# Query-block loops of three GAT layers written out in full instead of looped, on four engines

## The edit

The four hardware loops of the factored path become Python loops, so every block is emitted as instructions of its own, with constant addresses and constant semaphore counts. The helper `hold`, a wait followed by an increment of an otherwise unused semaphore, keeps that increment only where the count comes from a register. The helper is also used outside the loops, so constant waits of the other stages lose their increment too. The general path keeps its loops.

```diff
@@ hold
             engine.wait_ge(semaphore, count)
-            engine.sem_inc(idle, 1)
+            if not isinstance(count, int):
+                engine.sem_inc(idle, 1)
@@ block.sync, factored
-                with sp.Fori(0, BLOCKS_G - 1) as q:
+                for q in range(BLOCKS_G - 1):
@@ block.tensor, factored
-                with pe.Fori(1, BLOCKS_G // 2) as qq:
+                for qq in range(1, BLOCKS_G // 2):
@@ block.scalar, factored
-                with act.Fori(0, BLOCKS_G - 2) as last:
+                for last in range(BLOCKS_G - 2):
@@ block.vector, factored
-                with dve.Fori(1, BLOCKS_G - 1) as q:
+                for q in range(1, BLOCKS_G - 1):
```

## What the kernel has to compute

```python
def gat(h, adj, W, a):                       # layers 1, 2, 3
    Wh = h @ W
    e = leaky_relu((Wh @ a[:128])[:, None] + (Wh @ a[128:])[None, :], 0.2)
    attention = softmax(where(adj > 0, e, -9e15), axis=1)
    return attention @ Wh                    # layer 2: elu of it

h = relu(layernorm(x)); x = x + dot_attention(h, ...)
for W, a in layers:
    h = relu(layernorm(x)); x = x + gat(h, adj, W, a)
```

## The kernel as it stood

| | before |
|---|---|
| median of 3 runs | 2741.07 us (2739.78 to 2743.4) |
| the profiled execution | 2740.76 us, span 2739.0 us |
| mean granted TensorE clock | 0.986 of full speed |
| PE busy | 2617.4 us, 96% |
| DVE busy | 2189.9 us, 80% |
| ACT busy | 757.3 us, 28% |
| PE ps L487 in the chain that ended last | 57% of the span |

### Its profile

How to read it: one execution, slowest core, us unless ns; L and a number is a source line. 1 busy time by engine, 2 the same in 40 slices (tenths; PEclk the granted TensorE clock), 3 DMA queues, 4 the chain that set the end, 5 groups by cost and what they waited for, 6 DMA issues and landing times.

```text
span 2739.0 us, 53181 instructions
## 1 busy us (share of the span) xinstructions
PE 2617.4 (96%) x21506; PEld 2575.7 (94%) x21506; DVE 2189.9 (80%) x3080; ACT 757.3 (28%) x987; POOL 666.8 (24%) x379
## 2 busy tenths in 40 slices
PE   4799999999999998999999979999999989999998
PEld 2699999999999997999999969999999879999998
DVE  6988888888888876888888858888888778887887
ACT  5565556665556653000000010111010110000000
POOL 0377667777667760000000000000000000000000
PEclk8999999999999999999999989999999989999999
DMA  6866766666666610222222212222222212222222
GB/s 251 300 222 202 219 197 199 218 219 202 220 196 198 211 63 19 70 71 72 69 71 69 72 50 70 70 70 70 70 70 70 70 53 70 70 71 77 80 70 81
DMA packets 69659, 329.72 MB, mean 120 GB/s; under 512 B 6320, under 2 KB 7216, under 8 KB 68784
## 3 DMA queue, kind: packets, MB, share of 16 engines
q1 hardware_dynamic: 69424, 326.26, 36.4%
HBM read 279.84 MB, written 46.40 MB: 119 GB/s over the span
## 4 chain that ended last, share of the span: by engine, by line
PE 91%; DVE 4%; issue 2%; POOL 2%; ACT 1%; DMA 1%; DVEq 0%; SPq 0%; POOLq 0%; ACTq 0%
PE ps L487 57%; PE ps L428 18%; PE ps L401 4%; PE ps L400 4%; PE ps L402 4%; POOL arena L337 2%; PE ps L361 1%; PE ps L364 1%; DVE arena L804 1%; PE ps L351 1%; DMA stage<-adj_dram 0%; DVE stats L733 0%; PE ps L419 0%; ACT arena L593 0%; DVE arena L924 0%
## 5 line engine op out<-in xcount | busy, mean ns | idle before, releaser
L924 DVE SCALAR_TENSOR_TENSOR arena<-arena,T,key_hi 128x768 f32<-128x768 uint8 (+1 forms) x1152 | 1144.0, 1016 | 271.7 <-PE ps L487 266.9
L487 PEld LDWEIGHTS ps<-U,arena 128*128 128x128 f32 x9216 | 1035.5, 192 | 21.3 <-issue 11.8
L487 PE MATMUL ps<-U,arena 128*128 128x129 f32 x9216 | 1037.5, 276 | 18.1 <-DVE arena L924 18.1
L337 POOL TENSOR_TENSOR arena<-arena,max_all 128x768 f32<-128x768 f32 x360 | 644.5, 1842 | 332.7 <-ACT max_all L616 332.7
L428 PE MATMUL ps<-U,arena 128*128 128x129 f32 x4608 | 572.8, 275 | 2.0 <-ACT arena L626 2.0
L428 PEld LDWEIGHTS ps<-U,arena 128*128 128x128 f32 x4608 | 563.9, 191 | 2.5 <-issue 1.7
L487 PEld LDWEIGHTS ps<-stage,arena 128*128 128x128 f32 x4608 | 518.6, 192 | 14.7 <-issue 8.6
L487 PE MATMUL ps<-stage,arena 128*128 128x129 f32 x4608 | 519.8, 276 | 12.2 <-DVE arena L924 12.2
L804 DVE SCALAR_TENSOR_TENSOR arena<-stage,ps 128x768 f32<-128x768 uint8 x384 | 365.9, 953 | 153.2 <-PE ps L402 152.0
L815 DVE TENSOR_TENSOR ps<-ps,arena 128x768 f32<-128x768 f32 x352 | 340.2, 966 | 12.1
L609 ACT ACTIVATE stage<-stage 128x1536 uint8<-128x1536 int32 x192 | 282.5, 1472 | 218.8 <-DVE arena L804 191.7
(11 more groups left out here) (102 smaller groups left out, 794.8 us busy)
## 6 DMA issues: line engine op xcount, KB each, us to landing
stage<-adj_dram SPq DMA_DIRECT2D x192, 768.0 KB, 5.0
key_hi<-mask_scr SPq DMA_DIRECT2D x96, 1152.0 KB, 5.8
mask_scr<-stage SPq DMA_DIRECT2D x64, 576.0 KB, 6.4
G<-g_scr SPq DMA_DIRECT2D x14, 384.0 KB, 3.2
X<-x_dram SPq DMA_DIRECT2D x4, 768.0 KB, 9.1
arena<-keys_dram SPq DMA_DIRECT2D x1, 3072.0 KB, 17.5
g_scr<-key_lo SPq DMA_DIRECT2D x8, 384.0 KB, 2.8
U<-values_dram SPq DMA_DIRECT2D x1, 3072.0 KB, 15.3
```

Source lines behind the costliest of these rows:

```text
L337: pool.tensor_tensor(held(n), held(n), max_of(b).unsqueeze(1).to_broadcast([P, 2, WA]), ALU.subtract).then_inc(sub_done, 1)
L487: mm = pe.matmul(bank(2 * s + c // 3, 512)[:, (c % 3) * E:(c % 3 + 1) * E], pring[:, j % RING, c * P:(c + 1) * P], U_of[l][:, j, :], start ...
L924: dve.scalar_tensor_tensor(out=pring[:, j % RING, :].rearrange(two, h=2), in0=R[:, ds(q * WG, WG)].rearrange(two, h=2), scalar=T[:, j:j + ...
```

## Forecast, written ahead of the run

The prediction took TensorE's matmuls to bound the GAT layers, with only its loop's jumps back showing. From 2741.1 us it took 10.2 us for six stops and 0.3 us for increments, giving 2730.6 us, between 2726 and 2735.

## On the chip

Faster: a run takes 0.59% less time than it did.

| | before | changed |
|---|---|---|
| median, first timing | 2740.64 us (4 runs, 2739.78 to 2743.4) | 2724.83 us (4 runs, 2724.19 to 2726.02) |
| median, timed once more | 2742.17 us (9 runs, 2740.01 to 2744.69) | 2727.51 us (5 runs, 2725.51 to 2728.36) |
| profiled execution | 2740.76 us, span 2739.0 us | 2726.02 us, span 2724.2 us |

The ratio of the first timing is 0.9941 (95% interval 0.9924 to 0.9958), that of the second 0.9945 (0.9931 to 0.9958). The change is faster by 15.8 us in the first and by 14.7 us in the second; the two profiled executions differ by 14.8 us in span. The first timing lies just under the predicted range, the second inside it.

The account below looks back on a forecast made before the run.

Parts of the forecast that it names:

- TensorE sets the pace, and register counts cost it nothing inside a block: GAT layers: TensorE's matmuls run without a gap, layer 3's first four blocks at 64.9 us each; constants gain nothing inside blocks.
- The jumps are TensorE's own, although the trace names VectorE as releaser: TensorE's loop, layer 1: the earlier jump costs 1.56 us though VectorE is ahead, so the named releaser is not the cause.
- The jumps of the other engines are hidden by the ring of six tiles: Loop ends of VectorE, ScalarE and the mask queue are hidden by six buffered tiles, some 8 us.
- The sum, 10.2 us for six stops: TensorE's jumps back after blocks 3 and 5 of three layers: mean 1.71 us each, 10.2 us saved when written out.
- The 0.3 us for dropped increments: Constant waits at layer starts and ends: increments dropped there save an estimated 0.3 us.
- The slower side: TensorE's 18 formerly looped block passes: late straight code loses 1 us more each, about 2759 us; slower by over 0.2%: 0.02.

## Review

### Why the prediction was right about the cause and wrong about the size

**Main cause.** TensorE's hardware loop jumped back six times, twice in each GAT layer, and at each jump the matmuls stood still for 1.55 to 2.07 us. With TensorE's loop alone written out the kernel took 2729.93 us, 12.5 us less than before; with that loop alone put back into the changed kernel it took 2740.3 us, 12.8 us more than the changed kernel's 2727.5 us. The prediction named this cause, but forecast 10.5 us in all where 15.8 us were measured, and 14.7 us in a second timing.

**TensorE sets the pace, and register counts cost it nothing inside a block.** Right. With everything written out, a stretch of 504 matmul instructions takes 56.28 us, to the digit what it took inside the loop.

**The jumps are TensorE's own, although the trace names VectorE as releaser.** Right. TensorE's queue sat in the compare-and-branch for 3.35 us while the matmuls ran on for 2.1 us. A jump back over a few instructions, at the same places, took at most 0.24 us on the queue and left the kernel at 2727.3 us, level with the changed kernel's 2727.5 us. It is the far target that costs. The queue of instructions moved 187 packets in every kernel in which TensorE looped over its blocks and 174 in every other, the one with the near jumps included.

**The jumps of the other engines are hidden by the ring of six tiles.** Right that they do not show: with TensorE alone written out no stop is left in the layers. But there was little to hide. VectorE's jump back over its block took 0.28 to 0.36 us, those of ScalarE and the mask queue 0.31 us at most, a tenth of TensorE's, so the ring's 8 us were not put to the test.

**The sum, 10.2 us for six stops.** This is the main step that failed: the term took the length of the gap between matmuls, 1.71 us as the mean of four, for the price of a jump, and was too small. All six stops read from the trace make 10.6 us (1.55, 1.60, 1.74, 2.07, 1.91, 1.76). What the term left out shows when whole stretches are compared: 26.81 + 29.74 us of matmuls around a stop against 56.28 us without one, 0.27 us more, six times 1.6 us. Together it is 12.3 us, and 12.5 us were measured. The 0.27 us has two parts. Matmul instructions without a stop start 0.112 us apart (56.28 us for 504) and are recorded for 0.275 us each, so a gap read from the end of one to the start of the next leaves out 0.16 us. And the first instruction after the second stop of layer 1, in the kernel before, takes 0.37 us, the others 0.28 us (duration in ns, min/median/max):

```profile
L487 PE MATMUL ps<-U,arena x12: 275/275/373, 1478.6 to 1479.9; 128*128 128x129 f32 x12
```

That is 0.10 us more, at a granted clock of 1.00; what makes it longer is not shown. The price of a stop is the difference of whole stretches with and without it, not the length of the gap.

**The 0.3 us for dropped increments.** These are the increments of an unused semaphore after waits with a constant count. The term was too small as well: in the 34 us ahead of layer 1 alone they give 1.16 us, from the chains. Dropping them alone left the kernel at 2741.96 us, level with before, as VectorE's wait after its branch grew by 2.3 us. That wait, for nothing that the profile shows, after VectorE's branch over the general path, was not in the prediction at all. It fell by 2.6 us at layer 2 and rose by 2.4 us at layer 1, so its net part in this result is 0.2 us. That the two nearly cancel is luck. With the increments put back the kernel took 2726.0 us, 1.5 us less than the changed one timed beside it, a difference within the scatter but of the sign that the shorter wait gives.

**The slower side.** That straight code would be late on TensorE was rightly held unlikely: layer 3 runs 517.08 us without a gap when written out.

**The range.** 2726 to 2735 us was too narrow on its fast side. The mis-sized terms are worth 2.1 us for the jumps and 0.9 us for the increments, which turns a forecast of 10.5 us faster into 13.5 us. Measured were 15.8 us in the first timing and 14.7 us in the second. No run puts the remaining 2.3 and 1.2 us down to a cause. The two timings of the changed kernel differ by 2.7 us in their medians, and runs of the kernel before spread over 6 us (2738.98 to 2744.95), so such a remainder is within the scatter, which is as wide as the terms in dispute.

### What to carry to other kernels

Where one engine is busy without a gap, look at its loop's jumps back. A far jump costs what its branch takes on the queue less the queue's lead, plus the restart, here 2.1 us each (12.5 us for six), whatever releaser the trace names. Read the duration of the branch on each engine's queue and the wait behind it, and write out the loop in which they are long and not hidden; here that was TensorE's alone. An edit that changes the code ahead of a branch can change the wait after it by 2.3 to 2.6 us in either direction, so a result of that size needs the branch read in both traces before it is put down to the edit.

### What the runs showed of the hardware

- A taken compare-and-branch on TensorE's queue took 3.35 to 3.85 us back over a body of two blocks, some 2460 recorded instructions, in the kernel before (3.31 to 3.89 us over the 18 jumps of the three kernels with this loop). Back over a few instructions it took 214 to 241 ns. Where a loop ended and nothing was jumped, it took 76 to 83 ns.
- VectorE's jump back over some 200 recorded instructions took 0.28 to 0.36 us up to the next instruction. Between 200 and 2460 instructions no run shows where the cost sets in.
- TensorE's queue ran 2.1 us ahead of the matmuls at the jump, so about half of a far jump shows (1.55 of 3.35 us, 1.91 of 3.71 us).
- VectorE's wait after its forward branch over the general path was 0.47 to 0.54 us or 2.85 to 3.08 us at layers 1 and 2, the same in kernels with the same code ahead of the branch, and 0.15 or 0.16 us at layer 3. On TensorE's queue the same branch took 3.32 to 3.90 us at layers 1 and 2 and 0.22 to 0.35 us at layer 3, in all eight traces. It is hidden there: in layer 1 of the kernel before it ended at 1068.3 us, and the first matmul started at 1070.05 us, when VectorE had made its first tile. That VectorE's long wait is the fetch of the target is likely by analogy with TensorE; no run varied the distance on VectorE.
